# Reordering the TensorE, VectorE and GpSimd work of one attention step, with constant products added behind the last step

### What is the reference?

```python
h = _L0_tok_ref(x, ...)                      # patch embedding, 37 tokens an image
h = jnp.concatenate([h, txt], axis=1)        # 114 tokens an image
h = h + _L0_attn_ref(_layernorm(h), w_attn, w_proj)
h = h + _L0_ffn_ref(_layernorm(h), gate_w, w1, b1, w2, b2)

# attention
attn = jnp.einsum('bhqd,bhkd->bhqk', q, k) * DK ** (-0.5)
attn = jnp.where(mask, -jnp.inf, attn)
attn = jax.nn.softmax(attn, axis=-1)
out = jnp.einsum('bhqk,bhkd->bhqd', attn, v)
out = jnp.einsum('btc,oc->bto', out, w_proj)
```

### What does the change do?

Another order within each step.

On TensorE the four masks now come ahead of the sums, and the next image's scores directly behind the sums. The products with the values move into the next step, behind its scores. The transposes of group 0 come ahead of the output projection, and the value projection goes behind the transposes of groups 1 to 3. On VectorE the second norm's aggregated statistics come ahead of the copy of group 2. On GpSimd the first norm of a later image waits until VectorE has written the second norm of an earlier one. Ten constant products of the mask go ahead of the first token counts in the last step that has an image, and five more ahead of the first expert block.

```diff
@@ GpSimd
                     pool.wait_ge(xnT_ps, s + 1)
+                    if not early(s, 2):
+                        pool.wait_ge(x2n_ready, s - 1)
                     normalise(ahead, par)
@@ TensorE
-            def keep_awake(times):
+            def keep_awake(times, idle=bank[6]):
                 for n in range(times):
-                    pe.matmul(bank[6][0:T, 0:HG * T], ident_bf[:, :], mask_bf[:, :, :].rearrange("p h t -> p (h t)"),
+                    pe.matmul(idle[0:T, 0:HG * T], ident_bf[:, :], mask_bf[:, :, :].rearrange("p h t -> p (h t)"),
                               start=True, stop=True)
...
                             if c == EC - 1:
                                 ins.then_inc(scores_ps, 1)
+                if b is not None:
+                    pe.wait_ge(v_copied, b + 1)
+                    if not early(b, 1):
+                        pe.wait_ge(o_done, b)
+                        pe.wait_ge(resid_done, b)
+                    for c in range(EC):
+                        for v in range(2):
+                            for j in range(PAIRS):
+                                out = O[32 * j:32 * j + 32, c * T:(c + 1) * T]
+                                ins = pe.matmul(out, v_pad[:, 1 - par, PAIRS * c + j, 2 * v:2 * v + 2, :]
+                                                .rearrange("p u d -> p (u d)"), probsT[:, j, c, v, :],
+                                                start=(c == 0 and v == 0), stop=(v == 1), skip_group_check=True)
+                    ins.then_inc(pv_ps, 1)
                 if r is not None:
                     if b is not None:
                         pe.wait_ge(rsum_done, b + 1)
...
                 if n is not None:
                     project_qk(n, 1 - par)
+                if f is not None:
+                    probs_T(0)
                 if b is not None:
                     pe.wait_ge(o_done, b + 1)
...
                 if r is not None:
                     find_logits(r)
+                if m is not None:
+                    pe.wait_ge(v_copied, f + 1)
+                    norm_T(m, par)
                 if f is not None:
-                    probs_T(0)
+                    probs_T(1)
+                    probs_T(2)
+                    probs_T(3)
                 if n is not None:
                     if f is not None:
                         pe.wait_ge(v_copied, f + 1)
                     pe.wait_ge(xnT_copied, n + 1)
                     project_v(n, 1 - par)
-                if m is not None:
-                    norm_T(m, par)
                 if f is not None:
-                    probs_T(1)
-                    probs_T(2)
-                    probs_T(3)
-                    if n is not None:
-                        for g in range(NG - 1):
-                            next_mask(g)
-                    probs_copied(2)
-                    probs_copied(3)
+                    for g in range(NG):
+                        probs_copied(g)
+                        if n is not None:
+                            mask(g)
                     if b is not None:
-                        pe.wait_ge(resid_done, b + 1)
                         pe.wait_ge(rsum_done, b + 1)
...
                     if n is None:
+                        pe.wait_ge(ranks_kept, 2)
+                        keep_awake(10, A)
                         pe.wait_ge(tokens_tagged, 1)
                         tell(V[:, 0:2 * EARLY], tagged1, FIRST, 0, 2).then_inc(tokens_ps, 1)
...
                     ins.then_inc(sums_ps, 1)
-                    for c in range(EC):
-                        for v in range(2):
-                            for j in range(PAIRS):
...
-                    ins.then_inc(pv_ps, 1)
-                    if n is not None:
-                        next_mask(NG - 1)
...
-            pe.wait_ge(ranks_kept, 2)
+            keep_awake(5, A)
             block_T(0, 0)
@@ VectorE
                     dve.wait_ge(ln2_chain, b + 1)
+                if r is not None and not choosing:
+                    keep_logits(r)
+                if b is not None:
+                    dve.bn_aggr(mv2[:, 1 - par, :], six2[:, 1 - par, :]).then_inc(ln2_stats, 1)
                 if f is not None and not routing:
                     dve.wait_ge(pT_ps, NG * f + 3)
...
                        .then_inc(pT2_copied, 1)
-                if r is not None and not choosing:
-                    keep_logits(r)
-                if b is not None:
-                    dve.bn_aggr(mv2[:, 1 - par, :], six2[:, 1 - par, :]).then_inc(ln2_stats, 1)
```

More of the change, by code:

```diff
@@ L967, in probs_copied @@
                         pe.wait_ge(pT_copied, 3 * f + min(g, 2) + 1)
-                def next_mask(g):
-                    probs_copied(g)
-                    mask(g)
                 if f is not None:
```

### What did one profiled run look like?

How to read it: one execution, slowest core, us unless ns; L and a number is a source line. 1 busy time by engine, 2 the same in 40 slices (tenths; PEclk the granted TensorE clock), 3 DMA queues, 4 the chain that set the end, 5 groups by cost and what they waited for, 6 DMA issues and landing times.

```text
span 380.5 us, 9673 instructions
## 1 busy us (share of the span) xinstructions
PE 350.0 (92%) x3332; PEld 302.6 (80%) x3332; DVE 282.3 (74%) x570; ACT 192.0 (50%) x471; POOL 104.4 (27%) x176
## 2 busy tenths in 40 slices
PE   4979988898999999999994899999999999999992
PEld 2657666787888887888863699899999999999991
DVE  1865688988888888888899627438787787877860
ACT  1472255544555555555564145246575665656640
POOL 5542532122222222222000400423333424224221
PEclk9999999999999999999998599999999999999998
DMA  7572039940000000000002686954665657563100
GB/s 185 146 246 70 30 120 350 349 149 27 26 26 25 25 25 25 25 25 25 25 27 95 209 301 234 361 195 152 218 223 185 250 170 252 187 204 132 32 2 0
DMA packets 24998, 50.89 MB, mean 134 GB/s; under 512 B 2206, under 2 KB 15239, under 8 KB 24847
## 3 DMA queue, kind: packets, MB, share of 16 engines
q1 hardware_dynamic: 21351, 42.15, 33.4%
q0 software_dynamic: 2816, 7.64, 6.1%
q10 hardware_dynamic: 808, 0.79, 0.7%
HBM read 44.37 MB, written 7.21 MB: 136 GB/s over the span
## 4 chain that ended last, share of the span: by engine, by line
PE 71%; DVE 13%; DMA 5%; issue 3%; POOL 3%; ACT 3%; SPq 1%; DVEq 0%; POOLq 0%; ACTq 0%
PE bank L1069 18%; PE bank L1081 12%; PE bank L888 5%; PE bank L960 5%; DMA rows_room<-token_rows,from_row 4%; PE bank L980 4%; PE bank L900 4%; PE bank L1094 4%; PE bank L1031 4%; DVE w_ring L1450 3%; PE bank L1038 3%; DVE smax L1443 3%; ACT experts L641 3%; PE bank L894 2%; PE bank L996 2%
## 5 line engine op out<-in xcount | busy, mean ns | idle before, releaser
L1069 PE MATMUL bank<-blkT,w_ring 128*128 128x128 f32 x704 | 83.6, 278 | 0.0
L1069 PEld LDWEIGHTS bank<-blkT,w_ring 128*128 128x128 f32 x704 | 82.1, 194 | 0.2
L775 ACT ACTIVATE rows_room<-bank,b1T 128x128 f32<-128x128 f32 x176 | 49.8, 366 | 28.8 <-PE bank L1069 28.7
L730 ACT ACTIVATE w_ring<-w_ring 114x456 f32<-114x456 f32 x64 | 36.4, 582 | 33.5 <-DVE w_ring L1450 33.4
L765 ACT ACTIVATE w_up<-experts 128x1024 fp32r x34 | 34.1, 1050 | 35.5 <-PE bank L1081 32.4
L571 POOL DMA_INDIRECT rows_room<-token_rows,from_row x22 | 22.9, 1043 | 78.6 <-DVE blk_out L1595 72.5
L1443 DVE TENSOR_REDUCE smax<-bank 114x4 f32<-114x456 f32 x64 | 38.7, 625 | 3.5 <-PE bank L980 3.3
L513 POOL TENSOR_TENSOR rs<-mv,eps 114x1 f32<-114x1 f32 (+2 forms) x23 | 4.4, 190 | 132.4 <-DVE mv L1535 99.6
L1582 DVE TENSOR_TENSOR w_low<-experts,w_up 128x1024 fp32r<-128x1024 f32 x34 | 40.0, 1219 | 0.1
L1081 PE MATMUL bank<-w_up,act_up 128*128 128x256 f32 x136 | 39.9, 293 | 0.0
L1450 DVE TENSOR_TENSOR w_ring<-bank,smax 114x456 f32<-114x456 f32 x64 | 38.6, 623 | 0.0
(11 more groups left out here) (177 smaller groups left out, 644.7 us busy)
## 6 DMA issues: line engine op xcount, KB each, us to landing
w_ring<-in_L_ffn_w_dram SPq DMA_DIRECT2D x22, 1024.0 KB, 4.9
experts<-in_L_ffn_w_dram SPq DMA_DIRECT2D x8, 1024.0 KB, 12.3
token_rows<-work SPq DMA_DIRECT2D x16, 228.0 KB
experts<-in_x_dram SPq DMA_DIRECT2D x3, 576.0 KB, 7.2
rows_room<-in_txt_dram SPq DMA_DIRECT2D x1, 1232.0 KB
attn_w<-in_L_ffn_b_dram SPq DMA_DIRECT2D x1, 1024.0 KB, 8.9
experts<-in_L_tok_W_proj_dram ACTq DMA_DIRECT2D x2, 384.0 KB, 5.8
experts<-in_L_attn_w_attn_dram SPq DMA_DIRECT2D x1, 768.0 KB, 4.8
```

What stands on the lines that cost most here:

```text
L730: act.activation(probs[:, g, :, :], probs[:, g, :, :], ACT.Exp, scale=float(DK) ** -0.5)\
L775: ins = act.activation(actT[:, par, c, :], bank[2 * par + c // 4][:, c % 4 * 128:(c % 4 + 1) * 128], ACT.Gelu, bias=b1T[:, bass.ds(e * FC ...
L1069: ins = pe.matmul(bank[2 * par + n][:, j * 128:(j + 1) * 128], w1_now[:, slot, c, f * 128:(f + 1) * 128], blkT[:, par, c, :], start=(c == ...
```

### What were the times without the change?

| | before |
|---|---|
| measured, median of 3 (lowest to highest) | 382.81 us (382.31 to 383.17) |
| profiled execution, its own time | 382.35 us |
| span of the profiled execution | 380.5 us |
| TensorE products busy | 350.0 us (92%) |
| VectorE / ScalarE / GpSimd busy | 282.3 / 192.0 / 104.4 us |
| mean granted TensorE clock | 0.978 |
| starts of the query and key projection in successive steps, on the chain | 139.64, 149.45, 159.23, 169.04, 178.81 us |

### What did the forecast say?

The prediction took TensorE to set the pace of the attention, a step lasting 9.8 us. From 382.8 us it added 2 us for the loop and took off 1.05 us for the tail: 383.7 us, within 380.0 to 386.5.

### What happened to the run time?

About level: a run takes 0.44% more time than it did.

The changed kernel takes 383.99 us (median of 20 runs, 382.78 to 385.94), the kernel before, beside it, 382.34 us (20 runs, 380.9 to 384.0). The ratio is 1.0044, with a 95% interval of 1.0030 to 1.0057: slower by about 1.65 us. The profiled execution took 384.52 us with a span of 382.6 us.

What follows compares the result with a forecast made beforehand.

Steps and rivals of the forecast that it cites:

- a slowdown of 0.95 us: Whole kernel: 2 us lost over the attention steps against about 1.05 us won at the tail, from 382.8 to 383.7 us.
- a chance of only 0.42: Whole kernel: the chance given to a time slower by over 0.2%; faster by over 0.2% had 0.37, within 0.2% 0.21.
- The size of the wait: Attention step, transposes of group 0: TensorE idles some 0.5 us until ScalarE's first exponential ends.
- where the prediction had 0.33 us: Attention step: TensorE reaches the transposes of group 0 about 0.33 us earlier, the last mask having moved ahead of the sums.
- 0.6 us lost: Attention step: some 0.5 us of idle TensorE at the transposes of group 0 and 0.1 us at those of group 3.
- 0.45 us won: Attention step: small waits saved, 0.2 us at the masks, 0.1 us ahead of the sums, 0.15 us at the last mask.
- 0.15 us net: Attention step: what each step loses, 0.6 us lost against 0.45 us won.
- about 13 steps: Attention loop: the number of steps that each lose 0.15 us, together +2 us.
- 1.05 us won: Tail: 0.45 us from the scores and 0.6 us from the clock, about -1.05 us together.
- 0.45 us for the scores: Tail, step that routes: scores directly behind the sums take away VectorE's wait of 0.45 us on the chain.
- 0.6 us for the clock: Tail, first 32 expert products: constant products holding the clock up would return 0.87 us, of which 0.6 us was counted.

### Why was the prediction right, and where its terms were off?

**The main cause.** The change made the attention step longer, from 9.80 us to 10.04 us over ten steady steps (98.00 us to 100.36 us), because TensorE now comes to the transposes of group 0, the first of the four groups of heads, before ScalarE has finished the exponential they read, and nothing is left in front of them to fill the time. That wait is 0.32 us a step. With only the middle of the step put back in the old order, the rest of the change kept, the step was 9.83 us and the ratio to the kernel before 0.9991 (0.9970 to 1.0012) in place of 1.0044. With only the transposes of group 0 moved forward in the kernel before, the step was 10.60 us and the kernel took 391.4 us against 383.0 us. With the value projection of the changed kernel moved ahead of these transposes as cover, the step was 9.84 us; with it moved only ahead of the other groups' transposes, the wait stayed at 0.32 us and the step was 10.23 us. The clock does not explain the slowdown: the mean granted clock was 0.986 to 0.995 in the changed kernel's 20 runs, and 0.966 to 0.983 in 42 runs of the kernel before. The forecast, a slowdown of 0.95 us for this reason, had the sign and the cause right; measured were 1.65 us. That the times lie closer, 383.7 us predicted and 383.99 us measured, is partly luck: the forecast was counted from 382.81 us, the median of three runs of the kernel before, and its median of 20 runs was 382.34 us. It also gave slower a chance of only 0.42.

**Why the wait is paid in full.** Sums, reciprocal, maxima, subtraction, exponential, transposes and sums again form a ring. In the changed kernel it takes 5.17 us from the start of the sums to the start of group 0 (138.24 to 143.41) and 4.87 us from there to the next sums (148.28), which is the whole step. Idle time on this ring cannot be caught up elsewhere. The output projection could not step in: its input was ready at 142.20 us, but it started at 143.85 us, behind group 0. The Trainium skill (TensorE: Matmul & The Clock Gate, "Step-by-step: what each phase is for") says that matmuls stay in program order and only weight loads are pulled ahead; the trace agrees: neither the products of the output projection nor its weight loads, the first at 143.76 us, came ahead of group 0, whose own weight load had stood idle for 0.32 us.

**The size of the wait.** The prediction put it at 0.5 us, from the end of the query and key projection, 141.43, to the end of the exponential, 141.94. The right reading is from the start of the next product, 141.26, which was earlier than that modelled end and gives 0.68 us; moved alone, the transposes waited 0.75 us. In the whole change the wait is smaller because VectorE gained more than was counted: measured from the start of the sums, the exponential ends 0.60 us earlier (5.72 to 5.12 us), and TensorE would be ready only 0.18 us earlier (5.04 to 4.86 us, with 1.78 us for the query and key projection), where the prediction had 0.33 us. Of the 0.60 us, 0.26 us lie ahead of the reciprocal, which no longer waits for the second norm, and 0.27 us between it and the maxima, which no longer wait for the scores. The prediction counted this second gain only at the tail.

**The balance within the step.** The prediction set 0.6 us lost against 0.45 us won, 0.15 us net. By starts of TensorE's groups, before and after:

| part of the step | before, us | after, us |
|---|---|---|
| sums to transposed normalised rows (before with the last mask, 0.33) | 3.01 | 2.82 |
| these rows | 0.25 | 0.26 |
| query and key projection, with the wait behind it | 1.78 | 2.09 |
| from there to the masks | 3.88 | 4.01 |
| masks (three before, four after) | 0.86 | 0.86 |

Only 0.33 us was won, at the masks, where four now fit where three had stood. Lost were 0.31 us at the new wait, 0.13 us among the transposes and projections, and 0.14 us between the sums and the normalised rows (2.82 against 3.01 less 0.33). Net 0.26 us lost in this step, 0.24 us on average. Even the gain at the masks hangs on the value projection that now stands behind groups 1 to 3: in the three kernels that put it ahead of them, the four masks took 1.13 to 1.14 us, because they waited for the copies of the transposed probabilities.

**The number of steps.** The prediction multiplied by about 13 steps. Ten are steady. In the three before them VectorE sets the pace (in the kernel before, TensorE idles for 1.17 us ahead of a mask until VectorE's copy is done, at 64.92 us), and they became shorter: 32.88 us to 31.98 us. There VectorE had waited for the scores behind its reciprocal (0.46 us ahead of the maxima at 57.38 us), and the scores now come directly behind the sums. With only the middle part put back in the old order these steps kept their gain (10.63 to 10.68 us). The first step, which the prediction did not count, became longer: where the clock held, it took 7.2 us from the first maxima to the first sums in place of 6.6 us.

**The tail.** The prediction counted 1.05 us won: 0.45 us for the scores in the step that routes, and 0.6 us for the clock. Both mechanisms show: from the sums of image 14 to the end of the tags it took 13.37 us before and 12.78 us after, and the first 32 expert products fell from 4.65 us to 3.57 us. From those sums to the end of the 32 products the changed kernel won 2.42 us, but 0.85 us of this is the gather ahead of the first expert block, which landed after 4.32 us in place of 5.17 us and was not forecast.

The constant products by themselves are worth nothing that can be measured: put alone into the kernel before, the ratio was 1.0009 (0.9984 to 1.0035). What failed is the step from a faster stretch to a faster kernel. The constant products delay the token counts (to 0.47 us behind the tags here, 1.33 us when put in alone, 0.15 us before), but that is not where the gain went: put in alone, they still won 1.64 us up to the end of the 32 products. In the seven profiles whose chain runs through the gather ahead of the first expert block, it landed 11.7 to 12.3 us after the expert weight loads ahead of it were issued, though it started 6.9 to 8.2 us after them. So a later start did not make a later landing; that those loads set it was not tried.

Nor did the constant products hold the clock through. Of the six profiled kernels that have them (the changed kernel, four variants of it, and the kernel before with them alone), in the three where the ten ran at the full clock (2.10 us) the first 32 expert products fell into the lower one and took 4.9 to 5.2 us; in the three where those took 3.57 us, the ten had taken 3.29 or 4.02 us.

What was won is lost behind that point: from the end of the first 32 products to the end of the span, all six took 1.1 to 1.8 us longer than the kernel before, and the kernel before with only the transposes of group 0 moved, which has no constant products, 0.3 us less. In the six, the gather behind the second token counts, which the chain runs through, landed after 6.6 to 7.0 us in place of 6.0 us. Why it landed later was not tried. From the sums of image 14 to the end, the six took 184.2 to 186.0 us, and the kernel before, in its one profile, 185.4 us: on average the forecast gain of the tail is not there.

**What cancelled.** The ten steps lost more than forecast (2.4 us against 2), the first step lost some 0.6 us and the three steps behind it won 0.9 us, neither of which was forecast, and of the tail's forecast gain of 1.05 us nothing is left at the end of the span on average. These parts add up to about 2.1 us; measured were 1.65 us. The total is near the forecast in part because its errors offset each other.

### What carries over to other kernels?

When an in-order engine is moved nearer to the front of a ring of waits, check for each group that moves whether its input is done at the new place, and count from the start of the product that could run next, not from the modelled end of the one before. Work whose inputs are long ready (here the value and output projections) is worth most directly in front of the instruction that would wait. Follow what constant products win at the clock to the end of the kernel: here put in alone they shortened one stretch by 1.64 us, and the kernel was no faster.

### What did the runs show of the hardware?

Ten constant products of 114x456 took 2.10 us in three kernels, 3.29 us in the changed kernel, and 4.02 us in two others; where the granted clock of their stretch was read, it was 1.00 in the first group, 0.84 falling to 0.50 in the changed kernel, and 0.50 in most of it in the last. The Trainium skill (TensorE: Matmul & The Clock Gate, "What's actually happening") names two levels, 1.2 and 2.4 GHz; the traces agree, with undisturbed stretches at 0.50 or at 1.00 and values between only where the clock changed within a stretch. When the clock fell was not fixed by the order of the first step: with the same order the stretch from 46 to 56 us ran at 0.83 in one profile and at 1.00 in three others. Among the 20 runs of the changed kernel, the ten with a mean granted clock of 0.986 to 0.988 had a median of 384.75 us, the ten at 0.990 to 0.995 one of 383.20 us; so a difference of 1.5 us between single runs of this kernel goes with the clock, nearly as much as the change itself cost.
